# Two attentions with opening tables of their own, earlier loads, and an unrolled second layer with another order

### Which function is being tuned?

```python
# layer 0: 16 heads of 8, causal
q, k, v = proj(q_heads), proj(k_heads), proj(v_heads)      # of layernorm(x)
scores = einsum('bhqd,bhkd->bhqk', q, k) / sqrt(8)
out = einsum('bhqk,bhkd->bhqd', softmax(causal(scores)), v)
x = x + out.reshape(B, S, 128) @ output_proj.T
# layer 1: 16 heads of 64, keys and values from a latent of 32
q = einsum('bld,dhk->blhk', x, Wq); latent = x @ Wkv_down
k, v = einsum('blc,chk->blhk', latent, Wk_up), einsum('blc,chk->blhk', latent, Wv_up)
y = einsum('bhqk,bkhd->bqhd', softmax(causal(einsum(q, k) / sqrt(64))), v)
x = x + einsum('bqhd,hdo->bqo', y, Wout)
```

### What was edited?

Each `Order` gets a table `opening` for step 0: the second group's six lead units no longer run ahead of step 0 but in it, so all its units stand in step 0. The second group's operands are loaded from within the projection (after store 4 in layer 0, store 5 in layer 1) instead of between the last stores; the first projection leaves its last three stores, not two, to the attention's block. A one-column exponential at the start of ScalarE's program loads its table. ScalarE's wait for the stores out of the buffers lent to the projection is split: the first part ahead of piece 0, the rest ahead of piece 2. Layer 1's steps are all written out, and its table (blocks, mark, units, values, outs) is another one.

```diff
     DEPTH, VDEPTH = len(ring), len(v1)
-    TAIL = NST - 2
+    TAIL = NST - 3
     with ExitStack() as c:
...
                 store(sp, s)
-                if s == TAIL:
-                    operands.load(sp, (0, 1))
-            operands.load_v(sp, (0, 1))
 
...
                         operands.load_v(sp, (0, 0))
+                    if s == 4:
+
+                        sp.wait_ge(set_up, CONSTANTS + VDEPTH + 2)
+                        operands.load(sp, (0, 1))
+                        operands.load_v(sp, (0, 1))
 
...
 
-    def __init__(self, blocks, mark, units, values, outs):
-        self.blocks, self.mark, self.units, self.values, self.outs = blocks, mark, units, values, outs
+    def __init__(self, blocks, mark, units, values, outs, opening):
+        self.blocks, self.mark, self.units, self.values, self.outs, self.opening = blocks, mark, units, values, outs, opening
 
...
                  22, 22, 23, 23, 23, 24, 25, 25, 26, 28, 28, 28, 29, 30, 31, 31, 31, 32, 33, 33, 34),
-                (11, 17, 21, 27, 27, 30, 35, 39, 44), (15, 19))
-ORDER_1 = Order(((1, 0), (2, 0), (7, 0), (5, 0), (6, 0), (7, 1), (5, 1), (0, 0), (6, 1), (3, 0), (4, 0), (4, 1)),
-                4,
-                (0, 1, 1, 1, 2, 2, 3, 4, 5, 5, 6, 6, 8, 9, 10, 11, 11, 11, 11, 14, 14, 14, 15, 16, 16, 16),
-                (3, 10, 10, 13, 18, 18, 18, 18, 18), (7, 8))
+                (11, 17, 21, 27, 27, 30, 35, 39, 44), (15, 19),
+                (0, 0, 0, 0, 2, 2, 2, 3, 4, 5, 7, 7, 8, 8, 9, 9, 9, 11, 11, 11, 12, 13, 14, 14, 15, 15, 16, 17, 17, 17, 18,
+                 18, 19, 19, 20, 21, 22, 22, 23, 23, 24, 24, 24, 25, 26, 26, 28, 28, 29, 29, 30, 31, 31, 31, 32, 33, 33, 33))
+ORDER_1 = Order(((4, 0), (1, 0), (7, 0), (5, 0), (6, 0), (0, 0), (5, 1), (4, 1), (2, 0), (7, 1), (3, 0), (6, 1)),
+                2,
+                (0, 0, 0, 0, 2, 3, 3, 3, 5, 6, 6, 6, 8, 9, 9, 9, 10, 11, 12, 13, 13, 13, 14, 15, 15, 17),
+                (4, 8, 12, 12, 16, 16, 16, 19, 19), (7, 10),
+                (0, 0, 0, 0, 0, 0, 0, 1, 2, 2, 2, 3, 4, 6, 6, 6, 6, 7, 9, 9, 9, 10, 10, 11, 11, 13, 13, 13, 14, 15, 15, 17))
 
...
 
-def attention(k, name, HG, VD, scale, operands, out, work, begin, before_loads, order, PBUF, lent=()):
+def attention(k, name, HG, VD, scale, operands, out, work, begin, before_loads, order, PBUF, looped, lent={}):
     nc, sem = k.nc, k.sem
...
     HEAD_DONE = [max(n for (head, _, _), n in MAXIMA.items() if head == h) for h in range(HG)]
-    start_units = [(*x, 0, 0) for x in chain] + [(*x, 1, 0) for x in chain[:LEAD]]
+    start_units = [(*x, 0, 0) for x in chain]
     NLEAD, NU = LEAD, len(chain)
-    START_MAXIMA = NRED + MAXIMA[start_units[-1][1:4]]
     WIDTH = SEQ // HALVES
...
 
-    assert order.units[NU - LEAD] < NSLOT - 1
+    assert order.units[NU - LEAD] < NSLOT - 1 and order.opening[NU] < NSLOT - 1 and len(order.opening) == NU + LEAD
+    assert order.values[0] >= HG
 
     ahead_units = [(*x, a, slot) for (x, a), slot in zip([(x, 1) for x in chain[LEAD:]] + [(x, 2) for x in chain[:LEAD]], order.units)]
+    opening_units = [(*x, a, slot) for (x, a), slot in zip([(x, 1) for x in chain] + [(x, 2) for x in chain[:LEAD]], order.opening)]
     out_units = [("o", 0, 0, half, -1, slot) for half, slot in enumerate(order.outs)]
...
         held = sb("held", [P, BANKS + NP], F32)
+        table = sb("table", [P, 1], F32)
         s_ps = [c.enter_context(nc.psum_tensor(name + f"S{i}", [P, WIDTH], F32)) for i in range(BANKS)]
...
 
-            return NU + NLEAD if at(g, 0) else nth(g, NU + HALVES, NU - HALVES + (0 if at(g, NG - 1) else NLEAD))
+            return NU if at(g, 0) else nth(g, NU + HALVES, NU - HALVES + (0 if at(g, NG - 1) else NLEAD))
 
...
 
-            return (NU + NLEAD if at(g, 0) else g[1] * (NU + HALVES) + NU - HALVES + (0 if at(g, NG - 1) else NLEAD)) % BANKS
+            return (NU if at(g, 0) else g[1] * (NU + HALVES) + NU - HALVES + (0 if at(g, NG - 1) else NLEAD)) % BANKS
 
...
                 return in_order(out_units + [x for x in ahead_units if x[4] == 1])
-            return ahead_units if at(g, 0) else in_order(out_units + ahead_units)
+            return opening_units if at(g, 0) else in_order(out_units + ahead_units)
 
...
 
-            for r in range(GROUPS):
-                step((0, r))
-            with eng.Fori(1, 1 + IN_LOOP) as u:
-                for r in range(GROUPS):
-                    step((u, r))
-            for r in range(NG - GROUPS * (1 + IN_LOOP)):
-                step((1 + IN_LOOP, r))
+            written = GROUPS if looped else NG
+            for n in range(written):
+                step(divmod(n, GROUPS))
+            if looped:
+                with eng.Fori(1, 1 + IN_LOOP) as u:
+                    for r in range(GROUPS):
+                        step((u, r))
+                for r in range(NG - GROUPS * (1 + IN_LOOP)):
+                    step((1 + IN_LOOP, r))
 
...
 
-                                dve.wait_ge(red_done, START_MAXIMA)
+                                dve.wait_ge(red_done, NRED)
 
...
 
+                nc.scalar.activation(table[:, :], zero[:, 0:1], ACT.Exp)
                 for n, (kind, h, _, _, ahead, _) in enumerate(start_units):
...
                         set_row(act, (0, 0), h)
-                for stored in lent:
-                    act.wait_ge(*stored)
 
...
                             act.wait_ge(st_ready, nth(g, NSLOT, slot + 1))
+                            if at(g, 0) and h == 0:
+
+                                for stored in lent.get(p, ()):
+                                    act.wait_ge(*stored)
                             if h == 0 and not (at(g, 0) and p < PBUF):
...
 
-                        pe.wait_ge(red_done, START_MAXIMA)
+                        pe.wait_ge(red_done, NRED)
                         for b in range(SEQ // ST):
...
                 store(sp, s)
-                if s == TAIL:
-                    operands.load(sp, (0, 1))
-            operands.load_v(sp, (0, 1))
 
...
                         operands.load_v(sp, (0, 0))
+                    if s == 5:
+                        operands.load(sp, (0, 1))
+                        operands.load_v(sp, (0, 1))
 
...
                                                    [work[:, 6400 + n * D:6400 + (n + 1) * D] for n in range(3)])
-                attention(k, "a0", 4, 8, 8.0 ** -0.5, rows, rows_of_0, work, rest, wait_stored(stores + v_stores), ORDER_0, PBUF_0,
-                          stores[0:2] + v_stores)
+                attention(k, "a0", 4, 8, 8.0 ** -0.5, rows, rows_of_0, work, rest, wait_stored(stores + v_stores), ORDER_0, PBUF_0, True,
+                          {0: stores[0:2], 2: v_stores})
             wf = [sb(c, f"wf{i}", [P, 8, 512], F32R) for i in range(2)]
...
                 rest, stores = project_1(k, a_q, a["L1_attn_Wkv_down"], q1, k1, v1, rows, own + spare, v_rows)
-                attention(k, "a1", 2, 32, 64.0 ** -0.5, rows, rows_of_1, work, rest, wait_stored(stores), ORDER_1, PBUF_1)
+                attention(k, "a1", 2, 32, 64.0 ** -0.5, rows, rows_of_1, work, rest, wait_stored(stores), ORDER_1, PBUF_1, False)
             xh, xl = sb(c, "xh1", [P, TOK], F32R), sb(c, "xl1", [P, TOK], F32R)
...
```

### Where does the old version spend its time?

The page is one execution under the profiler, slowest core; times in us unless marked ns, Lnnn a source line. Parts: engine busy times, 40 slices in busy tenths (PEclk is TensorE's granted clock), DMA queues, the critical chain, the costliest instruction groups (busy, mean ns, idle before and its releaser), DMA issues. The chain is left out here.

```text
span 1989.2 us, 36615 instructions
## 1 busy us (share of the span) xinstructions
PE 1808.2 (91%) x9924; PEld 1193.4 (60%) x9926; DVE 1446.0 (73%) x6130; ACT 1189.1 (60%) x2252; POOL 617.3 (31%) x954
## 2 busy tenths in 40 slices
PE   5799999999976739985899999999999998899998
PEld 3456566566555538862455555555555568677886
DVE  6789889889647628857767777767677626877776
ACT  5177777777754739953355555556555567555554
POOL 2011111111113737760021212212121201566675
PEclk9599999999986969987799999999999998999999
DMA  6412212212050122235923232332323113356572
GB/s 193 126 23 38 40 24 37 37 26 37 5 218 17 45 70 70 67 98 198 294 55 81 55 81 63 72 73 62 80 54 80 30 66 89 88 119 140 103 134 55
DMA packets 91119, 161.12 MB, mean 81 GB/s; under 512 B 12700, under 2 KB 42538, under 8 KB 89552
## 3 DMA queue, kind: packets, MB, share of 16 engines
q1 hardware_dynamic: 85872, 150.81, 31.6%
q0 software_dynamic: 4992, 8.48, 1.3%
q10 hardware_dynamic: 96, 0.02, 0.0%
HBM read 112.68 MB, written 47.89 MB: 81 GB/s over the span
## 5 line engine op out<-in xcount | busy, mean ns | idle before, releaser
L753 ACT ACTIVATE a1work<-a1T 128x512 f32<-128x512 f32 x576 | 325.2, 598 | 266.4 <-PE a1T L856 263.0
L753 ACT ACTIVATE a0work<-a0T 128x512 f32<-128x512 f32 x576 | 318.5, 598 | 139.2 <-PE a0T L856 131.7
L701 DVE CUSTOM_DVE_ANT_0 a1ms<-a1S,mask_q 128x512 bf16<-128x512 f32 (+1 forms) x505 | 277.6, 585 | 118.8 <-issue 117.6
L701 DVE CUSTOM_DVE_ANT_0 a0ms<-a0S,mask_q 128x512 bf16<-128x512 f32 (+2 forms) x502 | 280.1, 585 | 37.7 <-issue 28.8
L836 PE MATMUL a1O<-a1work,a1v 128*33 128x512 f32 (+3 forms) x1536 | 273.5, 491 | 0.1
L856 PE MATMUL a0T<-a0q,a0k 128*128 128x512 f32 (+3 forms) x768 | 246.0, 368 | 7.7 <-ACT a0work L753 3.8
L856 PE MATMUL a1T<-a1q,a1k 97*128 97x512 f32 (+3 forms) x768 | 245.5, 375 | 5.5 <-DMA a1v<-scr_v 3.3
L797 PE MATMUL a0S<-a0k,a0q 96*128 96x512 f32 (+2 forms) x751 | 233.6, 372 | 8.3 <-DMA a0k<-scr_k 7.1
L2014 POOL TENSOR_TENSOR attn<-attn 128x512 f32<-128x512 f32 x136 | 201.6, 1497 | 106.2 <-DVE attn L1916 104.9
L797 PE MATMUL a1S<-a1k,a1q 96*128 96x512 f32 (+1 forms) x759 | 222.8, 362 | 1.4 <-PEq L1642 0.6
L856 PEld LDWEIGHTS a0T<-a0q,a0k 128*128 128x128 f32 x768 | 137.0, 190 | 118.3 <-ACT a0work L753 88.8
(11 more groups left out here) (340 smaller groups left out, 3498.7 us busy)
## 6 DMA issues: line engine op xcount, KB each, us to landing
attn<-scr_g SPq DMA_DIRECT2D x32, 1024.0 KB, 10.0
a1q<-scr_q SPq DMA_DIRECT2D x96, 256.0 KB, 4.2
a1k<-scr_k SPq DMA_DIRECT2D x96, 128.0 KB, 4.8
scr_q<-p_own SPq DMA_DIRECT2D x16, 512.0 KB, 4.2
scr_q<-attn SPq DMA_DIRECT2D x16, 512.0 KB, 5.4
a0q<-scr_q SPq DMA_DIRECT2D x48, 128.0 KB
a0k<-scr_k SPq DMA_DIRECT2D x48, 128.0 KB
scr_slots<-wp SPq DMA_DIRECT2D x1, 5980.0 KB, 18.5
```

The lines of the kernel that those rows point to most:

```text
L701: nc.vector.tensor_tensor_reduce(masked_s[spare][:, 0:c1 - c0], buf[:, 0:c1 - c0], k.mask_q[:, SEQ - w + c0:SEQ - w + c1], 1.0, floor, ALU ...
L753: nc.scalar.activation(prob_of(g, p)[:, h, :], t_ps[slot % 2][:, :], ACT.Exp, scale=scale)\
```

### What were the times without the change?

| | before |
|---|---|
| median of 3 runs | 1988.48 us (1986.85 to 1990.03) |
| profiled execution, its own time | 1990.92 us |
| its span | 1989.2 us |
| PE, DVE, ACT, POOL busy | 91%, 73%, 60%, 31% |
| first attention, first S to last output unit | 52.9 to 566.3 us |
| second attention, first S to last output unit | 968.6 to 1613.6 us |

### Faster or slower?

Run time stayed within half a per cent, down by 0.39%.

| | before | after |
|---|---|---|
| median of 15 runs each | 1990.03 us (1984.91 to 1995.72) | 1983.31 us (1977.09 to 1986.39) |
| ratio, 95% interval | | 0.9961 [0.9952, 0.9970] |
| profiled execution, its own time | 1990.92 us | 1980.06 us |

The account below looks back on a forecast made before the run. The prediction took TensorE to be full in the steps of both attentions. Its terms, 6 + 1.5 + 0.5 = 8 us off 1988.5, gave 1980.5 us, with a range of 1967 to 1992 us.

Parts of the forecast that it names:

- the second attention's steps: Second attention, 31 steps: the new table was to recover 0.2 us a step, 6 us in all.
- its opening: Second attention's opening: values of the next group loaded earlier were to let the first score matmul run sooner, 1.5 us.
- the first attention's: First attention's opening: the opening changes there were counted as 0.5 us of gain, the three stores as nothing.
- writing out the steps: Second attention: unrolling by itself worth about nothing, as written-out and looped steps both ran 5.5 matmuls per us.
- the score weight loads' waits for exponentials: Second attention's steps: these waits total 69.9 us, 2.2 us in each of 32 steps; a tenth was taken as recovered.
- the second score matmul wait for its row of maxima: Second attention's opening: the second score still needs the row sent at about 983, so only 1.5 us counted.
- three units move from ahead of the last head's row to behind it: First attention's opening: the moved units were taken as filled in, within a gain of 0.5 us.
- The early table load: Both openings: the 1.28 us load lay inside or ahead of a longer wait; in the second it counted nothing.

### Why the total was right and its terms were not

The forecast was 8 us off, made of 6 us from the second attention's steps, 1.5 us from its opening and 0.5 us from the first attention's. Measured were 7.8 us, between 6.0 and 9.5. The main cause of this outcome is the second attention: by the traces its steps, from VectorE's first to its last reciprocal, took 6.4 us less, as a tighter table and steps written out came together, and its opening 4.5 us less, as its loads came earlier. With the first attention put back as it was, the kernel was 11.5 us faster than before (ratio 0.9942 [0.9930, 0.9954]), and the first attention's part takes about 3.8 us of that away again. That the total came out so close is luck: the second opening was sized 3.0 us too small, and the first attention's part missed by about 4 us the other way.

**The steps: the size was right, the account of it was not.** A step of the second attention went from 19.43 to 19.22 us between reciprocals of VectorE, 6.1 us over the first 29 steps, as forecast (0.2 us a step). The forecast held that writing out the steps was worth about nothing, because steps written out and steps in the loop ran at the same 5.5 matmuls per us. That is so with the old table: written out alone, the kernel took 1.0001 [0.9990, 1.0011] of the time before. It failed for the two together. The new table alone, in the loop, took 0.9997 [0.9983, 1.0010] of the time before: its steps were 19.2 to 19.4 us, but the three steps at the turns, where one round of the loop ends and the next begins, took 20.7 us, which gave 4.5 us back. VectorE pauses there for 1.8 to 2.4 us with the old table and 3.1 to 3.2 us with the new one. Inside a round the old table left VectorE idle for 3.3 us at this place, beside five value products (4.5 us of TensorE), and the pause fell into that; the new one has two products (1.9 us) there and leaves it idle for 1.3 us. So the gain needs both parts, and a rate measured in the loop with one table said nothing about the loop with another.

The Trainium skill, in "Runtime: NRT & Kernel Launch", section "Instruction fetch mechanics", says that instructions are prefetched sequentially and that a taken branch to a target outside the pages held must fetch it before going on. The trace agrees in that VectorE stood 3.08 us at the turn, ahead of a unit already made, on nothing that the profile names, and that it takes up the same unit at once in the steps within a round; that it is a fetch, no run here shows.

**The mechanism that was forecast inside the step is not borne out, and the real one stays open.** The forecast put the loss of the old steps down to the score weight loads' waits for exponentials, and took a tenth of them as recovered; that this gave the right size was luck. Their wait for exponentials fell from 44.4 to 39.0 us in 400 us. But with the steps of the old table written out alone it fell further, to 34.3 us, and the steps stayed at 19.4 us; and all idle time ahead of these loads in the second attention rose from 116.6 to 139.5 us with the change, while the steps became shorter. So what these loads wait for is no measure of the step. TensorE's wait for VectorE's row maxima, 0.33 us a step, went altogether, which would fit. But moving the maxima unit back by a slot, S units forward, or one value product ahead of it shrank or ended that wait each time, and the steps became longer each time (19.5, 20.6 and 19.53 us), with new waits for ScalarE's copies, for banks, for exponentials. So the wait for maxima is not shown to be the cause either. Shown is that the new table as a whole takes 0.21 us off the step. TensorE, busy 100 of 100 us before and after, does not show where, as the ends of its matmuls are modelled.

**The second opening was sized too small: 4.5 us, not 1.5.** The mechanism was seen: the first score matmul waited until 988.56 for the values of the next group. The forecast then let the second score matmul wait for its row of maxima, sent at about 983, and counted only what lay between. In the run after the change the row, sent at 982.34, was there at 985.85, so the value load had been holding back the second score matmul too, and with it step 0: that matmul started 17.3 us behind the first S unit instead of 20.7. With nothing but the loads moved forward, the first reciprocal came 45.4 us after the first S unit instead of 49.4: 4.0 of the 4.5 us. TensorE's granted clock rose sooner too: in the window from 990 to 995 us it was 0.50 (1.2 GHz) before, at the end of an opening with idle time, and 0.93 after, near full (2.4 GHz).

**The first opening went the other way: a loss of about 3.8 us, not a gain of 0.5.** The forecast saw that three units move from ahead of the last head's row to behind it and took them as filled in. Four moved (11 stood ahead of the row before, 7 after), and they are not filled in: after the change TensorE was busy 43.92 of the 44.17 us between the row's arrival and the first reciprocal. In a kernel that differs from the one before only in the second attention's table, and whose row came equally late, 36.7 us behind the first S unit, that stretch was 41.23 us, and TensorE was full in it too. So 2.9 us were lost behind the row. TensorE's granted clock stayed at 0.50 (1.2 GHz) for 8.5 us of it instead of 4.25, worth about 2.1 us, and four units at 0.2 us make 0.8 us; these two are estimates from the traces, and why the clock rose later is not shown. With the first attention as it was and the rest changed, the ratio to before is 0.9942 instead of 0.9961. That the opening table is at fault, rather than the moved loads and stores, was not tried apart.

**The early table load counted nothing** in these traces, as forecast. The Trainium skill gives one as about 1283 ns in "ScalarE: Activation LUTs", section "What ACT_TABLE_LOAD costs". The trace agrees with 1.28 us, before and after, and it lay inside a longer wait for a DMA in both openings. It was not tried alone. In three kernels with the old opening, whose last row was there within 6 us, no such wait covered it, so there it may have cost something.

### What carries over to other kernels?

Run the parts of a change one by one and together: a tighter order and an unrolled loop were each worth nothing clear of noise here, and 6.4 us together, because the loose order had been hiding the turn of the loop and the tight one laid it bare. Where an opening waits for several things, follow each to its landing before counting what the removal of the last one gives. Work taken out of a wait has to be done behind it: here 7 units instead of 11 filled the wait for a row, and the step behind that wait, with TensorE full in it, took 2.9 us longer.

### What did the runs show of the hardware that was not expected?

At a turn of the loop VectorE stands still for 1.80 to 2.42 us (old table) and 3.08 to 3.17 us (new table) with its next unit already made; this costs time only where the pause is longer than the idle time that VectorE has at that place anyway, 3.3 us with the old table and 1.3 us with the new. A 4 KB row of maxima takes anything from 3.5 us to more than twice that. In the first attention it was sent at 79.80 us, beside 0.77 MB of loads issued from 74.15, and waited for until 87.94, 8.1 us later; with the old opening, beside the same loads, it was there within 6 us in three kernels and waited for up to 9.7 us in another. In the second attention's opening the same kind of row, sent at 982.34, was there at 985.85, 3.5 us later.
